# Factorization machine with a small network: a third chunk in the first group, one chunk fewer behind the loop, a wait moved into branches

## What was changed

The first group takes three chunks (HEAD) and three single chunks follow the loop (ENDS). SHARE, the columns that ScalarE squares, goes from 1280 to 1024 of 2048, and VectorE squares the rest. TensorE's wait for a pair's second group stands inside the branch of its slot instead of ahead of the three branches. Behind the loop, VectorE squares and scales the first two end chunks and ScalarE squares the last; the chunk that both shared, with its addition, is gone.

```diff
-HEAD = 2
-ENDS = 4
+HEAD = 3
+ENDS = 3
-SHARE = XW * 5 // 8
+SHARE = XW // 2
...
             act.wait_ge(embedded, GROUPS)
             nc.scalar.copy(emb_sb[:, :], emb[:, :]).then_inc(groups_copied, 1)
-            act.wait_ge(end_loaded[1], 16)
-            nc.scalar.activation(sqe[:, 1, :], xe[:, 1, :], ACT.Square).then_inc(end_squared, 1)
             act.wait_ge(embedded, GROUPS + 1)
             nc.scalar.copy(whole_sb[:, :], whole).then_inc(whole_copied, 1)
-            act.wait_ge(end_loaded[3], 16)
-            nc.scalar.activation(sqe[0:END_ROWS[3], 3, :], xe[0:END_ROWS[3], 3, :], ACT.Square).then_inc(end_squared, 1)
+            act.wait_ge(end_loaded[2], 16)
+            nc.scalar.activation(sqe[0:END_ROWS[2], :], xe[0:END_ROWS[2], 2, :], ACT.Square).then_inc(end_squared, 1)
...
             dve.wait_ge(end_g, 1)
-            dve.wait_ge(end_loaded[0], 16)
-            scaled(part[:, 0, :], xe[:, 0, :], 0, xe[:, 0, :], ALU.mult).then_inc(part_done, 1)
-            dve.wait_ge(end_loaded[2], 16)
-            scaled(part[:, 2, :], xe[:, 2, :], 2, xe[:, 2, :], ALU.mult).then_inc(third_scaled, 1)
-            dve.wait_ge(end_squared, 1)
-            dve.wait_ge(part_done, 1)
-            scaled(part[:, 1, :], sqe[:, 1, :], 1, part[:, 0, :], ALU.add).then_inc(ends_added, 1)
+            for t in range(2):
+                dve.wait_ge(end_loaded[t], 16)
+                nc.vector.scalar_tensor_tensor(out=part[:, t, :], in0=xe[:, t, :], scalar=ge[:, t:t + 1], in1=xe[:, t, :],
+                                               op0=ALU.mult, op1=ALU.mult).then_inc(part_done, 1)
...
                     square_products(1 - g).then_inc(squares_used, 1)
-                    if g == 1:
-                        pe.wait_ge(seconds, pair + 1)
                     slot = pe.to_reg(turn)
                     for r in range(RING):
                         with pe.If_eq(slot, r):
                             if g == 0:
                                 pe.wait_ge(loaded[r], (lap + 1) * 16)
+                            else:
+                                pe.wait_ge(seconds, lap * RING + r + 1)
                             emb_products(r, g).then_inc(embedded, 1)
...
             end_products(0)
             end_products(1)
-            end_products(2)
             pe.wait_ge(groups_copied, 1)
             row_product(whole, lambda q: xw[:, FOLD:FOLD + QUAD], quarters(emb_sb), QUAD)
-            end_products(3).then_inc(embedded, 1)
+            end_products(2).then_inc(embedded, 1)
```

More of the change, by code:

```diff
@@ L88, in build @@
         xe = sb("xe", [P, ENDS, B])
-        sqe = sb("sqe", [P, ENDS, B])
-        part = sb("part", [P, ENDS - 1, B])
+        sqe = sb("sqe", [P, B])
+        part = sb("part", [P, 2, B])
         sq = sb("sq", [P, 2, XW])
@@ L137, in build @@
         part_done = sem("part_done")
-        ends_added = sem("ends_added")
-        third_scaled = sem("third_scaled")
         groups_copied = sem("groups_copied")
@@ L295, in _ @@
                     nc.vector.tensor_tensor(sq[:, g % 2, SHARE:XW], x, x, ALU.mult).then_inc(dve_squared, 1)
-            def scaled(out, a, t, b, op):
-                return nc.vector.scalar_tensor_tensor(out=out, in0=a, scalar=ge[:, t:t + 1], in1=b, op0=ALU.mult, op1=op)
             dve.wait_ge(end_g, 1)
-            dve.wait_ge(end_loaded[0], 16)
-            scaled(part[:, 0, :], xe[:, 0, :], 0, xe[:, 0, :], ALU.mult).then_inc(part_done, 1)
-            dve.wait_ge(end_loaded[2], 16)
-            scaled(part[:, 2, :], xe[:, 2, :], 2, xe[:, 2, :], ALU.mult).then_inc(third_scaled, 1)
-            dve.wait_ge(end_squared, 1)
-            dve.wait_ge(part_done, 1)
-            scaled(part[:, 1, :], sqe[:, 1, :], 1, part[:, 0, :], ALU.add).then_inc(ends_added, 1)
+            for t in range(2):
+                dve.wait_ge(end_loaded[t], 16)
+                nc.vector.scalar_tensor_tensor(out=part[:, t, :], in0=xe[:, t, :], scalar=ge[:, t:t + 1], in1=xe[:, t, :],
+                                               op0=ALU.mult, op1=ALU.mult).then_inc(part_done, 1)
             dve.wait_ge(h1_done, 1)
@@ L420, in _ @@
             group_squares(3)
-            pe.wait_ge(third_scaled, 1)
-            row_product(fin, lambda q: par[:, C_ONE:C_ONE + 1], quarters(part[:, 2, :]))
+            pe.wait_ge(part_done, 1)
+            row_product(fin, lambda q: par[:, C_ONE:C_ONE + 1], quarters(part[:, 0, :]))
             for q in range(TILES):
                 second_layer(q)
-            pe.wait_ge(ends_added, 1)
+            pe.wait_ge(part_done, 2)
             row_product(fin, lambda q: par[:, C_ONE:C_ONE + 1], quarters(part[:, 1, :]))
             pe.wait_ge(end_g, 1)
-            pe.wait_ge(end_squared, 2)
-            row_product(fin, lambda q: ge[0:END_ROWS[3], 3:4], quarters(sqe[0:END_ROWS[3], 3, :]))
+            pe.wait_ge(end_squared, 1)
+            row_product(fin, lambda q: ge[0:END_ROWS[2], 2:3], quarters(sqe[0:END_ROWS[2], :]))
             pe.wait_ge(s2_done, 1)
```

## The computation

```python
# input_data 512 x 12500, factors 12500 x 16, W_lin 1 x 12500, all float32
x_reg = input_data @ W_lin.T + b_lin
emb = input_data @ factors
sum_squared = jnp.square(emb.sum(axis=1))
squared_sum = (jnp.square(input_data) @ jnp.square(factors)).sum(axis=1)
h = jax.nn.relu(emb @ W1.T + b1)          # 16 -> 128
h = jax.nn.relu(h @ W2.T + b2)            # 128 -> 64
dnn_out = h @ W3.T + b3
x = x_reg + 0.5 * (sum_squared - squared_sum)[:, None] + dnn_out
x = 0.5 + jax.nn.sigmoid(x) * 5.0
```

## Baseline

| | |
|---|---|
| median of 3 runs | 73.6 us (73.58 to 74.09) |
| the profiled execution | 73.73 us, span 71.9 us |
| TensorE busy (matmul) | 53.8 us, 75% of the span |
| VectorE busy | 36.4 us, 51% |
| ScalarE busy | 34.0 us, 47% |
| DMA moved | 26.61 MB, mean 370 GB/s |
| granted TensorE clock | full in all 40 slices |
| chain that ended last | DMA 69%, TensorE 16%, VectorE 6% |

### Profiler output for the unedited kernel

The page is one execution under the profiler, slowest core; times in us unless marked ns, Lnnn a source line. Parts: engine busy times, 40 slices in busy tenths (PEclk is TensorE's granted clock), DMA queues, the critical chain, the costliest instruction groups (busy, mean ns, idle before and its releaser), DMA issues.

```text
span 71.9 us, 1557 instructions
## 1 busy us (share of the span) xinstructions
PE 53.8 (75%) x531; PEld 13.5 (19%) x531; DVE 36.4 (51%) x86; ACT 34.0 (47%) x34; POOL 4.2 (6%) x14
## 2 busy tenths in 40 slices
PE   0799942795796775957967957957859999669950
PEld 0211200120200210301201202102003320035820
DVE  4651702923905807609419239058079474299530
ACT  6251602914906708509319139057079374277430
POOL 7400830000000000000000000000000000000000
PEclk9999999999999999999999999999999999999999
DMA  1999999999999999999999999999999999990000
GB/s 17 348 404 445 442 433 433 414 433 424 442 433 433 424 424 433 424 442 433 424 433 433 405 433 442 442 405 433 395 409 438 409 424 428 379 362 21 0 0 1
DMA packets 2843, 26.61 MB, mean 370 GB/s; under 512 B 322, under 2 KB 454, under 8 KB 1050
## 3 DMA queue, kind: packets, MB, share of 16 engines
q1 hardware_dynamic: 2842, 26.60, 88.2%
HBM read 26.59 MB, written 0.00 MB: 370 GB/s over the span
## 4 chain that ended last, share of the span: by engine, by line
DMA 69%; PE 16%; DVE 6%; issue 2%; SPq 2%; ACT 0%; DVEq 0%; POOLq 0%
DMA xw<-pairs 53%; DMA xw<-singles 16%; PE emb L326 10%; DVE sq L295 4%; PE fin L326 3%; PE sums L326 3%; DVE fsq L270 1%; PE h L415 1%; SPq L201 1%; SPq L191 1%; SPq L190 1%; SPq L203 0%; ACT sig L265 0%; DVEq L288 0%; DVE y L321 0%
## 5 line engine op out<-in xcount | busy, mean ns | idle before, releaser
L248 ACT ACTIVATE sq<-xw 128x1280 f32<-128x1280 f32 x24 | 29.5, 1265 | 32.5 <-DMA xw<-pairs 24.7
L326 PE MATMUL emb<-xw 128*17 128x512 f32 x192 | 26.1, 614 | 8.6 <-DMA xw<-pairs 7.9
L326 PE MATMUL emb<-sq,gz 128*18 128x512 f32 x192 | 26.7, 627 | 5.1 <-DVE sq L295 4.7
L295 DVE TENSOR_TENSOR sq<-xw 128x768 f32<-128x768 f32 x24 | 22.8, 949 | 0.0
L270 DVE SCALAR_TENSOR_TENSOR fsq<-xw 128x64 f32<-128x64 f32 x24 | 5.3, 223 | 29.8 <-DMA xw<-pairs 23.3
L326 PEld LDWEIGHTS emb<-xw 128*17 128x17 f32 x192 | 4.8, 98 | 27.8 <-DMA xw<-pairs 16.2
L326 PEld LDWEIGHTS emb<-sq,gz 128*18 128x18 f32 x192 | 4.9, 98 | 24.0 <-ACT sq L248 20.9
L293 DVE TENSOR_REDUCE gz<-fsq 128x4 f32<-128x64 f32 x24 | 5.3, 222 | 0.8
L329 PE MATMUL sums<-zeros 32*128 32x256 bf16 x1 | 0.4, 388 | 1.8 <-DVE pick L276 1.8
L225 POOL TENSOR_TENSOR fsqe<-fsqe 128x32 f32<-128x32 f32 (+3 forms) x4 | 1.6, 407 | 0.3
L238 ACT ACT_TABLE_LOAD x1 | 1.3, 1283 | 0.7 <-PEq L485 0.7
(11 more groups left out here) (46 smaller groups left out, 13.6 us busy)
## 6 DMA issues: line engine op xcount, KB each, us to landing
xw<-pairs SPq DMA_DIRECT2D x9, 2116.0 KB, 11.6
xw<-singles SPq DMA_DIRECT2D x4, 1058.0 KB, 10.3
xw<-second SPq DMA_DIRECT2D x1, 1108.0 KB, 5.8
xe<-ends SPq DMA_DIRECT2D x3, 256.0 KB, 11.7
xw<-first SPq DMA_DIRECT2D x1, 546.0 KB, 3.5
xe<-ends SPq DMA_DIRECT2D x1, 168.0 KB
par<-params SPq DMA_DIRECT2D x1, 105.0 KB, 12.0
out<-y SPq DMA_DIRECT2D x1, 2.0 KB
```

The costliest lines, as they stand in the source:

```text
L248: nc.scalar.activation(sq[:, g % 2, 0:SHARE], slot_row(g, 0, SHARE), ACT.Square).then_inc(act_squared, 1)
L295: nc.vector.tensor_tensor(sq[:, g % 2, SHARE:XW], x, x, ALU.mult).then_inc(dve_squared, 1)
L326: return nc.tensor.matmul(acc, weights, data, start=False, stop=True, skip_group_check=True)
```

## Measured

New time over old: 1.0084, so slower.

The changed kernel takes 74.33 us (median of 6, 74.16 to 74.42) against 73.75 us (median of 6, 73.58 to 74.09): ratio 1.0084, 95% interval 1.0066 to 1.0102. It is 0.6 us slower. That is inside the 1% band which had the chance 0.80, but outside the range of 73.3 to 74.2 us. The profiled execution took 74.34 us, its span is 72.6 us (before 73.73 and 71.9), with the full clock throughout; both profiled executions lie close to their kernels' medians.

A forecast was written before the change was run, and what follows sets the result against it. The prediction took the loop as bound by the transfers and summed the path from the last landing: +0.63 (landing) - 0.68 (branches) + 0.13 (squares) = about +0.1 us, giving 73.7 us, range 73.3 to 74.2.

The forecast's parts named there:

- The landing of the last group: End of the loop's transfers: the chunk moved to the front makes the last group land 0.63 us later, at about 63.45.
- the prediction's own sum: Path from last landing to end: +0.63 (landing) - 0.68 (branches) + 0.13 (squares, later gate) = about +0.1 us.
- The branches: TensorE behind the last group's wait: 0.68 us of issue would run while the previous group's squares are multiplied, saving 0.68 us.
- the two terms: Last group's path: +0.63 us for its later landing and -0.68 us for the branches.
- The squares' gate: Before the last group's products: VectorE's longer product releases the squares at 62.70, products start at about 63.6, +0.13 us.
- The tail: Behind the last products: path unchanged, dropped work stood in idle time, VectorE's end parts finish near 66.7, ahead of the relu.

## Review

### Why the prediction was wrong

**The main cause.** The last of the same bytes reaches the core 0.6 us later. With three chunks in the first transfer, all 16 DMA engines move data only from 3.1 us on, instead of 2.1, and the late ones stay late for the whole kernel: the engines' completions of one transfer spread over 0.98 us instead of 0.56. The last end chunk (the last of the single chunks multiplied behind the loop) completes at 66.23 us instead of 65.62, and its products, which every later step on the way to the end needs, start at 66.27 instead of 65.67: 0.60 us, the measured 0.6 us (73.75 to 74.33 us). With the chunk moved alone, the old wait and the old share kept, the landings were late as well, and the kernel took 74.70 us. With one chunk loaded behind the first pair, so that as many bytes stood ahead of the last group while the first transfer stayed as it was, the spread stayed 0.56 us and the last end chunk's products started at 65.68. That kernel took 74.00 us against 73.61 all the same: its span grew by 0.2 us, and the time outside the span, unchanged in the changed kernel, by 0.25 for a reason that is open. So the cause is shown by the landings, and only in part by the time.

**The landing of the last group: the step that failed.** The prediction added 0.63 us, the chunk's 262 KB at the rate of the running stream. It was 1.22 us (62.80 to 64.02). With 1.22 in place of 0.63 the prediction's own sum, less 0.68 for the branches and 0.13 more for the squares, comes to 0.67 instead of 0.1 us; measured, the last group's products started 0.59 us later (63.52 to 64.11). The 0.63 is nearly right for a chunk in a running stream: loaded behind the first pair it cost 0.69. It is wrong for one added to the very first transfer, where the engines are still starting. The profile shows it in the first window that differs: between 2 and 3 us the DMA share is 0.66 instead of 0.93. The 98 KB fewer that this second moved (225 against 323) are 0.24 us at 415 KB per us, an average over the engines; but three engines complete 0.3 to 0.4 us behind the other 13, and the landing waits for them. The loop keeps the delay, 1.16 us at the first pair, 1.19 at the eighth.

**The branches: right in size, not in worth.** That the 0.68 us of branches would run during the squares' products held: the last products start 0.09 us after the landing (64.02 to 64.11). But in the kernel before this saves nothing that can be measured. With only the wait moved it took 73.55 us against 73.64, ratio 1.0005, although the last products started at 62.84 instead of 63.52: the end chunks had not all landed. The prediction said that the last end chunk was already in before the fold (the product that adds the accumulator's copy, at 65.27 us), since the DMA rate had dropped from 240 to 21 KB per us at 65. It was not: it completed at 65.62 us, 0.05 before its products. A rate that is an average over 16 engines hides the last engine, and the last engine decides. So the prediction summed one path and missed that a second one, the end of the stream, was tied with it. In the kernel with one chunk loaded behind the first pair the two terms did nearly cancel: the last group landed 0.69 us later, the branches were out of the way, and its products started at 63.58 instead of 63.52.

**The squares' gate: right, and without weight.** VectorE's product took 1.22 us as forecast (0.95 before). The squares' products started at 63.23, not 62.70, because the group before had landed 1.18 us late as well (60.23 to 61.41). With the share put back they started at 62.93, the group's own products at 64.08 instead of 64.11, and the kernel took 74.22 us, ratio to before 1.0082 against 1.0084: the share costs nothing that can be measured, and the prediction's 0.13 us for it did not show.

**The tail: right, with one time off.** The prediction put the dropped end products, the dropped square and the dropped addition into idle time, and removing them indeed shortened nothing: behind the last end chunk both kernels run the same steps, 0.60 us apart at the first dense layer's relu (67.24 and 67.84). VectorE's end parts finished at 67.12 us, not near 66.7, as their second chunk landed only at 65.66; that is still ahead of the relu.

**Why the engines start late is settled only in part.** Reading the first transfer's rows 6,416 bytes apart instead of 4,368, with everything else as before, delayed the sixteenth engine from 2.1 to 2.7 us and cost 0.33 us (73.92 against 73.59). With the three-chunk transfer, 6,656 and 8,736 bytes gave 74.20 and 74.07 us against 74.33, never the old start; the one trace with 8,736 bytes is of its slowest execution (74.59 us), and there one engine falls behind only after the first two transfers. Cutting that transfer in two took 75.4 to 75.5 us, by a disturbance of its own (a spread of 1.5 to 1.7 us), so it does not tell what the length is worth. Whether the remaining 0.3 us or so come from the transfer's length or from other places in HBM was not separated.

### What to carry to other kernels

In a kernel that streams without a pause, the first transfers set how far apart the DMA engines run, and that distance reaches the last landing (0.98 us in the fourth transfer and 0.99 in the last group here): compare when all engines move data and how far one transfer's completions spread, before moving bytes between the ends of the stream, and prefer to move them behind the start. A wait removed from the last path is worth only the distance to the next bound (here 0.68 us of branches, and nothing measurable won); look for the last completion of the last load, not for the rate averaged over the engines.

### What was not expected of the hardware

- What the 16 engines are apart after the first transfers is kept for 60 us: the spread was 0.98 us in the fourth transfer and 0.99 in the last group, and 0.56 in both places' counterparts before (0.57 and 0.56).
- The distance between source rows, with the same bytes per row, moved the kernel by 0.33 us (ratio 1.0040, 1.0024 to 1.0056).
- A second small transfer at the head of the queue (2,048 bytes a row) raised the spread of all later transfers to 1.5 to 1.7 us and the time by about 1.1 us (75.4 and 75.5 against 74.33 us); the same 256 KB behind the first pair left the spread at 0.56.
